# Expert gates spread over feature rows through DRAM, feed-forward half moved by a slot, prologue reordered

**Trace summary.** One profiled execution on the slowest core, in us unless ns is written; L12 is line 12 of the kernel. 1 busy time (PEld: TensorE's weight loads), 2 busy tenths in 40 slices (PEclk: granted clock), 3 DMA queues, 4 the chain that ended last, 5 costly groups with the idle time before them and its releaser, 6 DMA issues.

```text
span 537.3 us, 13909 instructions
## 1 busy us (share of the span) xinstructions
PE 516.3 (96%) x5518; PEld 482.8 (90%) x5518; DVE 331.8 (62%) x812; ACT 295.6 (55%) x706; POOL 226.0 (42%) x239
## 2 busy tenths in 40 slices
PE   8799899999999999999999999999999999999885
PEld 5788789999999999999999999999999999988785
DVE  1757766876567764775567764675558664755263
ACT  2347666655636654556645665566645665566222
POOL 4235545453534444344524444444525344334211
PEclk9989999999999999999999999999999999999799
DMA  7414121100011000200011000200010000100000
GB/s 246 138 63 154 56 81 41 61 21 1 2 53 51 11 1 16 79 22 1 1 53 52 12 1 12 82 23 2 1 53 13 1 2 8 36 1 2 7 16 21
DMA packets 13086, 20.14 MB, mean 37 GB/s; under 512 B 1436, under 2 KB 9407, under 8 KB 12991
## 3 DMA queue, kind: packets, MB, share of 16 engines
q1 hardware_dynamic: 12776, 18.80, 11.5%
q10 hardware_dynamic: 246, 0.46, 0.3%
HBM read 15.79 MB, written 4.52 MB: 38 GB/s over the span
## 4 chain that ended last, share of the span: by engine, by line
PE 80%; DVE 8%; POOL 4%; ACT 4%; issue 3%; DMA 1%; DVEq 0%; ACTq 0%; POOLq 0%
PE psD L424 17%; PE psD L426 15%; PE psD L425 14%; PE psC L553 7%; PE psS L533 7%; PE psT L543 5%; PE psD L465 4%; PE psD L441 4%; POOL prob L1242 2%; PE psD L507 1%; DVE sm L1160 1%; PE psD L446 1%; DVE mx L1133 1%; ACT V L686 1%; PE psD L521 1%
## 5 line engine op out<-in xcount | busy, mean ns | idle before, releaser
L1257 POOL TENSOR_TENSOR prob<-prob,rc 69x552 f32<-69x552 f32 x64 | 77.6, 1213 | 138.4 <-DVE rc L1162 135.5
L424 PE MATMUL psD<-XT_hi,Wqkv_hi 128*128 128x276 f32 x384 | 123.4, 321 | 1.8 <-DVE XT_lo L831 1.4
L1242 POOL TENSOR_TENSOR prob<-prob,mx 69x552 f32<-69x552 f32 x64 | 70.8, 1107 | 118.3 <-DVE mx L1133 108.5
L426 PE MATMUL psD<-XT_hi,Wqkv_lo 128*128 128x276 f32 x384 | 112.1, 292 | 0.0
L425 PE MATMUL psD<-XT_lo,Wqkv_hi 128*128 128x276 f32 x384 | 111.5, 290 | 0.0
L1128 DVE TENSOR_TENSOR prob<-psS,bias 69x552 f32<-69x552 f32 x64 | 46.3, 724 | 59.5 <-PE psS L533 59.5
L424 PEld LDWEIGHTS psD<-XT_hi,Wqkv_hi 128*128 128x128 f32 x384 | 72.8, 190 | 7.7 <-issue 1.6
L425 PEld LDWEIGHTS psD<-XT_lo,Wqkv_hi 128*128 128x128 f32 x384 | 72.9, 190 | 0.0
L426 PEld LDWEIGHTS psD<-XT_hi,Wqkv_lo 128*128 128x128 f32 x384 | 72.4, 189 | 0.0
L1160 DVE TENSOR_REDUCE sm<-prob 69x8 f32<-69x552 f32 x64 | 45.9, 718 | 26.0 <-ACT prob L716 25.9
L686 ACT COPY V<-psD 69x512 f32<-69x512 f32 x64 | 37.3, 583 | 25.7 <-PE psD L465 24.5
(11 more groups left out here) (214 smaller groups left out, 1175.6 us busy)
## 6 DMA issues: line engine op xcount, KB each, us to landing
xt<-xp SPq DMA_DIRECT2D x9, 384.0 KB, 3.2
out<-act_f SPq DMA_DIRECT2D x7, 276.0 KB
stage<-wqkv SPq DMA_DIRECT2D x5, 384.0 KB, 3.1
h_res<-h SPq DMA_DIRECT2D x4, 276.0 KB
xt<-h SPq DMA_DIRECT2D x4, 276.0 KB
pos_rows<-posx SPq DMA_DIRECT2D x8, 128.0 KB, 3.0
text<-txt SPq DMA_DIRECT2D x8, 128.0 KB, 2.2
h<-txt SPq DMA_DIRECT2D x8, 128.0 KB
```

The costliest lines, as they stand in the source:

```text
L424: pe.matmul(out_ap, w[0], x[0], start=first, stop=False)
L426: return pe.matmul(out_ap, w[1], x[0], start=False, stop=last)
L1242: pool.tensor_tensor(pr[:], pr[:], mx[m % 2][:].unsqueeze(2).to_broadcast((S, 2 * GB, S)), ALU.subtract).then_inc(shifted, 1)
L1257: pool.tensor_tensor(pr[:], pr[:], rc[m % 2][:].unsqueeze(2).to_broadcast((S, 2 * GB, S)), ALU.mult).then_inc(probs_ready, 1)
```

**Timings so far.**

- time, median of 3 runs: 539.31 us (539.3 to 540.51)
- the profiled execution: 539.0 us, span in the trace 537.3 us
- TensorE matmul (PE) busy: 516.3 us, 96%
- weight load (PEld): 482.8 us, 90%
- VectorE (DVE): 331.8 us, 62%
- ScalarE (ACT): 295.6 us, 55%
- GpSimd (POOL): 226.0 us, 42%
- mean granted TensorE clock: 0.989 of full speed
- mean DMA rate: 37 GB/s

**Computes.**

```python
h = tok_ref(x, W, b, cls_token, pos_embedding, gamma, beta)  # patch embedding, class row, layer norm
h = concatenate([h, txt], axis=1)
h = h + attn_ref(layernorm(h), Wq, Wk, Wv, Wo, rel_bias_table)   # 16 heads of 64, softmax with bias
h = h + ffn_ref(layernorm(h), gate_w, Wu, Wv, Wo)
# ffn_ref
logits = einsum('bnd,de->bne', x, gate_w)              # 8 experts
topv, topi = top_k(logits, 2); w = softmax(topv)
u = einsum('bnd,edr->bner', x, Wu); v = einsum('bnd,edr->bner', x, Wv)   # 64 features an expert
Y = einsum('bner,erd->bned', silu(u) * v, Wo)
out = einsum('bnkd,bnk->bnd', take_along_axis(Y, topi), w)
```

**Patch.** For all groups but the last, the four "mix" matmuls go. "wT" transposes 8 gate rows (before: 8 high and 8 low parts), ScalarE copies them to gT, and spread_gates on the SyncE queue stores them in DRAM and loads them back twice, with each row repeated over 64 partitions, into gate_rows; mix_rows on VectorE multiplies from there. In the slots, "wob" goes from slot 0 of the next body into slot 7, the jobs of the back half move (most of them one slot earlier, "down" from slot 7 into slot 0 of the body behind), and the last body uses the same table as the others. In the tail, "down" and "yback" of the group before the last take the place of most keep_clock transposes. The output rows move from act_f to gate_rows, and the last weight pieces to other staging buffers. In the prologue, the class row's statistics come first, the layer norm of the first tile and the text is done ahead of that of the second tile, and the transposes of "xf" follow tile by tile.

```diff
     xf = [("xf", f, 0), ("xf", f, 1)] if f > 0 else []
+    spread = [("wT", k, 0)] if k < LAST else []
     first, second = {
-        0: (qk[:1] + [("yback", k - 1, 0), ("yback", k - 1, 1)] + qk[1:] + [("wob", k, 0)], [("wob", k, 1)] + v),
-        1: (qk + [("aback", k, 0), ("aback", k, 1)], tok + v),
-        2: (qk, v + [("xb", k, 0), ("xb", k, 1)]),
-        3: (qk + [("logit", k, 0), ("u", k, 0), ("v", k, 0)], [("u", k, 1), ("v", k, 1)] + v),
-        4: (qk + [("u", k, 2), ("v", k, 2)], [("u", k, 3), ("v", k, 3)] + v),
-        5: (v + xf + [("woa", a, 0)] + qk, [("woa", a, 1)]),
-        6: (qk[:1] + [("wT", k, 0)] + qk[1:] + [("mix", k, 0), ("mix", k, 1)],
-            v[:1] + [("mix", k, 2)] + v[1:] + [("mix", k, 3)]),
-        7: (qk + early_tok, v + [("down", k, 0), ("down", k, 1)]),
+        0: (qk + [("aback", k, 0), ("aback", k, 1)], v + [("down", k - 1, 0), ("down", k - 1, 1)]),
+        1: (qk + [("yback", k - 1, 0), ("yback", k - 1, 1)], tok + v[:1] + [("xb", k, 0), ("xb", k, 1)] + v[1:]),
+        2: (qk + [("logit", k, 0), ("u", k, 0), ("v", k, 0)], [("u", k, 1), ("v", k, 1)] + v),
+        3: (qk + [("u", k, 2), ("v", k, 2)], v),
+        4: (qk[:1] + spread + qk[1:] + [("u", k, 3), ("v", k, 3)], v),
+        5: (v + xf + qk, [("woa", a, 0)]),
+        6: (qk, v + [("woa", a, 1)]),
+        7: (qk + early_tok, v[:1] + [("wob", a, 0)] + v[1:] + [("wob", a, 1)]),
     }[n]
-    if b == LAST and n == 2:
-        second = v
-    if b == LAST and n == 3:
-        first = [("xb", k, 0), ("xb", k, 1)] + first
-    if b == LAST and n == 6:
-        first, second = [], v + [("wT", k, 0)] + [("mix", k, i) for i in range(FT)]
     there = [[j for j in part if j[0] == "tok" or 0 <= j[1] < GROUPS] for part in (first, second)]
     return there[0], there[1]
 
 
 BODIES = range(-1, GROUPS)
-TAIL = [("yback", LAST - 1, 0), ("yback", LAST - 1, 1)] + [(kind, LAST, i) for kind, i in (
-    ("wob", 0), ("wob", 1), ("aback", 0), ("aback", 1), ("xb", 0), ("xb", 1), ("u", 0), ("logit", 0), ("v", 0), ("u", 1),
-    ("v", 1), ("u", 2), ("v", 2), ("wT", 0), ("u", 3), ("v", 3), ("mix", 0), ("mix", 1), ("mix", 2), ("mix", 3))]
+TAIL = [("aback", LAST, 0), ("aback", LAST, 1), ("down", LAST - 1, 0), ("down", LAST - 1, 1), ("xb", LAST, 0), ("xb", LAST, 1),
+        ("yback", LAST - 1, 0), ("yback", LAST - 1, 1)] + [(kind, LAST, i) for kind, i in (
+            ("u", 0), ("logit", 0), ("v", 0), ("u", 1), ("v", 1), ("u", 2), ("v", 2), ("wT", 0), ("u", 3), ("v", 3),
+            ("mix", 0), ("mix", 1), ("mix", 2), ("mix", 3))]
 START = [("tok", 0, 0), ("tok", 1, 0), ("xf", 0, 0), ("xf", 0, 1)]
...
+        gT = sb("gT", [E, COLS])
+        gate_rows = sb("gate_rows", [P, FT, COLS])
...
-        y = act_f[:].rearrange("p t c -> p (t c)")[0:RT, 0:TILES * D].rearrange("p (t e) -> p t e", t=TILES)
+        y, y_last = (t[:].rearrange("p t c -> p (t c)")[0:RT, 0:TILES * D].rearrange("p (t e) -> p t e", t=TILES)
+                     for t in (gate_rows, act_f))
...
+            if i >= first_down:
+                return i - 2
...
+            def spread_gates(g):
+
+                job = Job("wT", g, 0)
+                sp.wait_ge(taken[job.bank], job.before + 1)
+                sp.dma_start(spread[g], gT[:]).then_inc(gates_stored, 16)
+                sp.wait_ge(gates_stored, 16 * (g + 1))
+                at_least(sp, stored, 16 * g)
+                at_least(sp, mixed, FT * g)
+                rows = spread[g].rearrange("(t a) c -> a t c", a=2)
+                for i in range(2):
+                    sp.dma_start(gate_rows[R * i:R * i + R, :, :], rows[i].partition_broadcast(R)).then_inc(gates_loaded, 16)
...
+                if 0 <= b - 1 < LAST:
+                    spread_gates(b - 1)
...
-                    if i == 0 and kind == "q":
-                        wait_taken(Job("xf", g, 0), Job("xf", g, 1))
-                        if g == 0:
-                            pe.wait_ge(clsT_ready, 1)
+                    if g == 0 and i == 0 and kind == "q":
+                        pe.wait_ge(clsT_ready, 1)
                     for k in range(KD):
+                        if i == 0 and kind == "q":
+                            wait_taken(Job("xf", g, k))
                         mm = three(ps[:, 0:COLS], [w[:, i, which, k, :] for w in Wqkv],
...
                 elif kind == "wT":
-                    pe.wait_ge(gate_ready, g + 1)
+                    if g < LAST:
+                        pe.wait_ge(gate_whole, g + 1)
+                    else:
+                        pe.wait_ge(gate_ready, 1)
+                    rows = E if g < LAST else 2 * E
                     for t in range(TILES):
-                        mm = pe.transpose(ps[0:2 * E, RT * t:RT * t + RT], gate_parts[:, t, :], ident[0:RT, 0:RT])
+                        mm = pe.transpose(ps[0:rows, RT * t:RT * t + RT], gate_parts[:, t, 0:rows], ident[0:RT, 0:RT])
...
             def tail(g):
-                dense("yback", g - 1, 0)
-                dense("yback", g - 1, 1)
-                dense("wob", g, 0)
-                dense("wob", g, 1)
...
+                dense("down", g - 1, 0)
+                dense("down", g - 1, 1)
+                keep_clock(10)
...
-                keep_clock(8)
+                dense("yback", g - 1, 0)
+                dense("yback", g - 1, 1)
...
+            keep_clock(20)
+            jobs = [Job("xf", 0, i) for i in range(KD)]
+            for t, rows in ((0, xn_tok[0]), (2, xn_text), (1, xn_tok[1])):
+                pe.wait_ge(ln_out["front"], 2 if t == 1 else 1)
+                for i, job in enumerate(jobs):
+                    mm = pe.transpose(psD[:, job.bank, P * t:P * t + P], rows[:, P * i:P * i + P], ident[:, :])
+                    if t == 1:
+                        mm.then_inc(dense_done, 1)
+            keep_clock(8)
...
                 elif kind == "wT":
-                    act.copy(wT[0:2 * E, :], ps[0:2 * E, 0:COLS]).then_inc(taken[job.bank], 1)
+                    if g < LAST:
+                        at_least(act, gates_stored, 16 * g)
+                        act.copy(gT[:, :], ps[0:E, 0:COLS]).then_inc(taken[job.bank], 1)
+                    else:
+                        act.copy(wT[0:2 * E, :], ps[0:2 * E, 0:COLS]).then_inc(taken[job.bank], 1)
 
             def high_part(g, t):
-                job = Job("mix", g, t)
-                act.wait_ge(taken[job.bank], job.before + 1)
+                if g < LAST:
+                    act.wait_ge(mixed, g * FT + t + 1)
+                else:
+                    job = Job("mix", g, t)
+                    act.wait_ge(taken[job.bank], job.before + 1)
...
             def tail(g):
+                dense("down", g - 1, 0)
+                dense("down", g - 1, 1)
                 rows_back(g, (2,)).then_inc(tail_rows_act, 1)
...
+            def mix_rows(g, t):
+                if t == 0:
+                    dve.wait_ge(gates_loaded, 32 * (g + 1))
+                dve.wait_ge(gated, g * FT + t + 1)
+                dve.tensor_tensor(act_f[:, t, :], gate_rows[:, t, :], act_f[:, t, :], ALU.mult).then_inc(mixed, 1)
...
+                w = ln["front"]
+                return dve.tensor_scalar(out, rows, w["mv"][:, i, 0:1], w["rs"][:, i:i + 1], ALU.subtract, ALU.mult)
 
             w = ln["front"]
             dve.wait_ge(cls_consts, 16 * 2)
             cls_gamma_rows()
+            cls_beta_rows()
+            cls_normal_rows()
             dense("tok", 0, 0)
             tok_stats(0)
-            cls_beta_rows()
+            dve.wait_ge(text_loaded, 16)
+            dve.bn_stats(w["st"][:, 2, :], text[:])
             tok_gamma_rows(0)
             tok_beta_rows(0)
             dense("tok", 1, 0)
             tok_stats(1)
-            cls_normal_rows()
-            tok_gamma_rows(1)
             dve.wait_ge(tok_final, 1)
             dve.bn_stats(w["st"][:, 0, :], tokx[0][:])
+            tok_gamma_rows(1)
             tok_beta_rows(1)
-            dve.wait_ge(text_loaded, 16)
-            dve.bn_stats(w["st"][:, 2, :], text[:])
+            dve.drain()
+            for i in (0, 2):
+                last = dve.bn_aggr(w["mv"][:, i, :], w["st"][:, i, :])
+            last.then_inc(early_aggr, 1)
+            dve.wait_ge(early_aggr, 1)
+            for i in (0, 2):
+                last = dve.tensor_scalar(w["ve"][:, i:i + 1], w["mv"][:, i, 1:2], EPS, None, ALU.add)
+            last.then_inc(early_var, 1)
             dve.wait_ge(tok_final, 2)
             dve.bn_stats(w["st"][:, 1, :], tokx[1][:])
             dve.drain()
-            for i in range(3):
-                last = dve.bn_aggr(w["mv"][:, i, :], w["st"][:, i, :])
-            last.then_inc(ln_aggr["front"], 1)
+            dve.bn_aggr(w["mv"][:, 1, :], w["st"][:, 1, :]).then_inc(ln_aggr["front"], 1)
             dve.wait_ge(ln_aggr["front"], 1)
-            dve.tensor_scalar(w["ve"][:, :], w["mv"][:, :, 1], EPS, None, ALU.add).then_inc(ln_var["front"], 1)
-            piece(0)
-            shift_of("front", 0)
```

(124 more changed lines are left out.)

**Predicted.** The prediction took TensorE, busy 96% of the span, to set the time in the steady bodies. Terms of 4 + 2 + 4 + 2 = 12 us off 539.3 gave 527.5 us, range 522 to 533.5.

**Outcome.** The kernel now needs 1.6% more time.

The changed kernel takes 549.1 us (547.88 to 549.82, 4 runs) where the kernel before takes 539.32 us: a ratio of 1.0164, 95% interval 1.0131 to 1.0197. It is 1.6% slower. The profiled execution took 549.43 us, with a span of 547.7 us in the trace.

The account below looks back on a forecast made before the run.

Parts of the forecast that it names:

- so I expect no new stall in the bodies: Bodies: gates have over a slot for their round trip, VectorE has room, mean DMA rate is 37 GB/s; no new stall.
- The way named for a slower end: Bodies: late gates stop VectorE, softmax behind it starves TensorE 2.5 us in each of 7, giving 545 us; slower: 0.05.
- Mix matmuls, forecast 4 us for 28: Steady bodies: removing 28 of 32 mix matmuls at 0.13 to 0.352 us each saves 3.6 to 9.9 us, taken as 4.
- Tail and last body, forecast 6 us: Last body: wT and mix off the chain, 2 us; tail: down moved to idle transposes' place, 4 of 5.7 us.
- the slow spacing that had been allowed for: Tail: the fill may still run at slow spacing; with wob's wait, a reason to take only 4 of 5.7 us.
- Prologue, forecast 2 us: Prologue: layer norm of two tiles done early and class row moved forward, avoiding the wait for one shared power; about 2 us.

**Why the prediction was wrong.**

The forecast was 527.5 us, 12 us faster; measured were 549.1 us, 9.8 us slower. The main cause is that TensorE, which had lost no more than 0.2 us to waits in a steady body before, now waits in three places of each: in slots 3 and 4 for the PSUM bank of u (1.1 us each), and in slot 5 for the transposed rows of the next group (1.0 us). A steady body takes 64.2 us where it took 60.9. With two edits to the order, ScalarE's exp put behind the evictions of u and v, and woa 0 (a projection of the attention's output) put back behind the transposes, the kernel takes 529.9 us and a body 60.7 us. Without the waits, then, the change gains 9.1 us on the kernel before in the same runs.

- **The step that failed** was "so I expect no new stall in the bodies". It rested on the gates' time for their round trip, on VectorE's busy share of 62% and on the DMA rate. None of these shows where in a slot an engine stands when a result is ready. The new table changed neighbours. The token rows, 1.6 us of VectorE, went behind the softmax's sum at the end of slot 2, right ahead of the scores of slot 3, which were then picked up 2.24 us after they began, where it had been 1.21 beside the same jobs before. The chain VectorE, GpSimd, exp ended that much later, tanh stood behind exp, and vT, which is now the third job behind u in the ring of three banks, needed the bank that tanh held. Moving the token rows to an idle place alone gave 538.2 us; moving exp alone gave 534.9 us; each cuts the same chain at another link. In slot 4 VectorE was later still, 3.0 us, behind the gates' weights, which the change moved there, and the text rows. No run moved these alone, but in the last body, which has no text rows, it was 1.45 us late there, and nothing waited.
- **Only moving jobs on TensorE helped less**: with u3 and v3 put back ahead of vback the kernel took 544.1 us, because the next job in the ring of three banks then waited for the same bank.
- **A lost filler**: woa 0, twelve matmuls, had covered the eviction of the rows' transposes. With it put back alone the kernel took 544.2 us.
- **The way named for a slower end**, late gates that stop VectorE, was not what happened: VectorE never waited for the gates, which landed some 8 us before their use. What it had right is that an engine that works in order would starve TensorE; it was ScalarE, behind a late VectorE. That its price, 545 us, lies near the measured time is luck.
- **Mix matmuls, forecast 4 us for 28**: with the matmuls put back into the kernel with both edits, a steady body took 0.8 us more, so one mix costs about 0.2 us of TensorE's time in its place, between the distance of two matmuls in a run, 0.13 us, and the duration of 0.35 us. The whole kernel took 6.4 us more, but the profiled run of it lost 3.4 us in its tail, where the granted clock had fallen to 0.50.
- **Tail and last body, forecast 6 us**: 10.1 us, 7.9 of them behind the last pair of heads, where wT, mix and down had stood, and 2.2 ahead of it, for which the forecast had no term. down took 3.1 us in all, where the statistics of the layer norm leave TensorE idle; the slow spacing that had been allowed for did not come. It had been there before the change: from 500 to 505 us the granted clock was 0.50 and down's 24 matmuls started over 5.4 us. Some 2.4 us of the gain is thus the clock, which the forecast had no term for. Why it stayed at 1.00 after the change was not tested.
- **Prologue, forecast 2 us**: 4.5 us in the profiled run. The first projection started 3.3 us earlier (23.35, not 26.66); the other 1.2 us are the clock again: before, its later matmuls started every 0.23 us (the granted clock was 0.65 on average from 28 to 32 us), after, every 0.13 us. In the runs that share this prologue the first pair came 2.6 to 6.3 us earlier than before, so its size is known only roughly.

Not settled: the kernel with both edits still has 3.8 us more than before in the second body and 1.0 us in the first, and its steady bodies win only 0.2 us where the mix alone is worth 0.8. In the second body its trace has 2.9 us of waits of TensorE where the kernel before has 0.2: 1.3 us ahead of the transposes of the normalised rows (for VectorE), 0.9 for ScalarE's copy of Q and 0.7 for the bank of u. What causes them was not tested, and the missing 0.6 us of the steady bodies, which show hardly a wait, was not traced.

**What to carry to other kernels.**

On a saturated in-order machine, check a new order of jobs by its neighbours, not by busy shares: for each PSUM bank, ask which instruction frees it, what stands ahead of that instruction in its engine's queue, and what the job that needs the bank next would wait for. An eviction queued behind an operation that waits for a long chain takes over the lateness of the whole chain. A job that looks free to move may be what covers another's latency.

**What the runs showed of the hardware that was not expected.**

The recorded idle time of TensorE understates a wait: vT started 1.55 us after vback where it is 0.43 us without a wait, 1.12 us lost, and the row shows 0.94 us of idle time. Matmuls overlap, so the tail of the one before still counts as busy; distances between starts show the loss in full.

The transfers of 276 KB that write each row of DRAM to 64 partitions landed in 4.1 us (median of 14), and VectorE never waited for them.

In the tail before the change TensorE's granted clock was 0.50 from 500 to 505 us (the lower level, 1.2 GHz); after the change it was 1.00 where the same matmuls ran. Before it fell, TensorE had stood waiting again and again: from 494.45 to 498 us it was busy for 2.2 of 3.6 us. Down's matmuls then started every 0.23 us instead of every 0.13.
